# Attention and routed experts on one core: a reordered stage between key folds and logits, with query weights stored in groups

## What was changed

It puts the third key fold ahead of the query vector's row sums, and moves the second batch's transposes, two groups of logits and their splits in the lists of TensorE, ScalarE and VectorE. The four low parts of the first early expert are made ahead of the scatters, and the split of the seventh probability tile ahead of an expert's cast. Five statistics, no longer six, are taken before the first normalisation. The query weights' high and low parts are written feature group by feature group, by ScalarE and GpSimd with strided reads, and TensorE reads 128 neighbouring columns in place of every fourth.

```diff
@@ helpers
+        def in_groups(v):
+            return v.rearrange("p (n q) -> p n q", n=KC)
+        def by_feature(v):
+            return v.rearrange("p (q n) -> p n q", n=KC)
...
-        FIRST = 6
+        FIRST = 5
@@ GpSimd, m over the four halves of query and key weights
-                pool.tensor_tensor(low[:, c, :], raw[m // 2][:, c, :], high[:, c, :], ALU.subtract).then_inc(qk_split, 1)
+                if m < 2:
+                    for k in range(c.start, c.stop):
+                        last = pool.tensor_tensor(in_groups(low[:, k, :]), by_feature(raw[0][:, k, :]),
+                                                  in_groups(high[:, k, :]), ALU.subtract)
+                    last.then_inc(qk_split, 1)
+                else:
+                    pool.tensor_tensor(low[:, c, :], raw[1][:, c, :], high[:, c, :], ALU.subtract).then_inc(qk_split, 1)
@@ GpSimd, scatters
+            for c in range(KC):
+                early_low(0, c)
             pool.wait_ge(zero_in, 48)
             pool.wait_ge(routed, 1)
...
-                if g < 2 * KC:
-                    early_low(g // KC, g % KC)
+                if KC <= g < 2 * KC:
+                    early_low(1, g % KC)
@@ ScalarE, qk_high
-                nc.scalar.copy(high[:, c, :], raw[m // 2][:, c, :]).then_inc(q_hi, 1)
+                if m < 2:
+                    for k in range(c.start, c.stop):
+                        last = nc.scalar.copy(in_groups(high[:, k, :]), by_feature(raw[0][:, k, :]))
+                    last.then_inc(q_hi, 1)
+                else:
+                    nc.scalar.copy(high[:, c, :], raw[1][:, c, :]).then_inc(q_hi, 1)
@@ ScalarE, order of the casts
             fold_high(KC)
+            fold_high(KC + 1)
             act.wait_ge(qk_split, 6)
             hi(GB)
             hi(GB + 1)
-            fold_high(KC + 1)
+            fold_high(KC + 2)
...
             hi(GB + 2)
             hi(GB + 3)
-            fold_high(KC + 2)
+            fold_high(KC + 3)
             normalise(GB + 6)
             normalise(GB + 7)
-            fold_high(KC + 3)
             act.wait_ge(rt_done, 1)
-            for g in range(GB + QB, G):
-                hi(g)
+            hi(GB + 4)
+            hi(GB + 5)
             act.wait_ge(rt_done, 2)
...
             t_hi(0, 0, 0)
+            hi(GB + 6)
+            hi(GB + 7)
+            t_hi(0, 0, 1)
             act.wait_ge(rt_done, 3)
...
-            for n in range(1, KC):
-                t_hi(0, 0, n)
+            t_hi(0, 0, 2)
+            t_hi(0, 0, 3)
...
+            pt_split(6)
             early_high(3)
-            pt_split(6)
@@ VectorE
-            for c in range(FIRST // 2):
-                dve.wait_ge(x_in[c], 16)
-                row_stats(0, 2 * c)
-                last = row_stats(0, 2 * c + 1)
+            for k in range(FIRST):
+                if k % 2 == 0:
+                    dve.wait_ge(x_in[k // 2], 16)
+                last = row_stats(0, k)
...
-                    dve.wait_ge(x_in[FIRST // 2], 16)
+                    dve.wait_ge(x_in[KC - 1], 16)
...
-            fold_low(KC)
             lo(GB)
             lo(GB + 1)
+            fold_low(KC)
             fold_low(KC + 1)
...
-            for g in range(GB + QB, G):
-                lo(g)
+            lo(GB + 4)
+            lo(GB + 5)
...
-            for n in range(KC):
-                t_lo(0, 0, n)
-                if n == 2:
-                    read_logits()
+            t_lo(0, 0, 0)
+            lo(GB + 6)
+            lo(GB + 7)
+            t_lo(0, 0, 1)
+            t_lo(0, 0, 2)
+            read_logits()
+            t_lo(0, 0, 3)
@@ TensorE, fold_keys
-                    last = product(sc[:, n // 2, n % 2, :], every_fourth(wq_h[:, c, :], n), every_fourth(wq_l[:, c, :], n),
-                                   wk_h[:, c, :], wk_l[:, c, :], c == 0, c == KC - 1)
+                    w = slice(n * P, (n + 1) * P)
+                    last = product(sc[:, n // 2, n % 2, :], wq_h[:, c, w], wq_l[:, c, w], wk_h[:, c, :], wk_l[:, c, :], c == 0, c == KC - 1)
@@ TensorE, order
             fold_keys(FOLDS[0])
             fold_keys(FOLDS[1])
+            fold_keys(FOLDS[2])
             sum_rows(0)
             turn(GB)
             turn(GB + 1)
-            fold_keys(FOLDS[2])
+            fold_keys(FOLDS[3])
+            sum_rows(1)
             turn(GB + 2)
             turn(GB + 3)
-            sum_rows(1)
-            fold_keys(FOLDS[3])
             pe.wait_ge(pre_done, 3)
+            pe.wait_ge(fold_l, KC + 1 + FOLDS.index(0))
+            logit_rows(0, 0)
             pe.wait_ge(lo_done, GB + QB)
-            pe.wait_ge(fold_l, KC + 1 + FOLDS.index(2))
             logit_rows(1, 0).then_inc(rt_done, 1)
             turn(GB + QB)
             turn(GB + QB + 1)
-            pe.wait_ge(fold_l, KC + 1 + FOLDS.index(0))
-            logit_rows(0, 0)
-            turn(GB + QB + 2)
-            turn(GB + QB + 3)
             pe.wait_ge(fold_l, KC + 1 + FOLDS.index(1))
             logit_rows(0, 1).then_inc(rt_done, 1)
...
             key_weights(0, 0, 0)
+            turn(GB + QB + 2)
+            turn(GB + QB + 3)
+            key_weights(0, 0, 1)
             pe.wait_ge(lo_done, G)
             logit_rows(1, 1).then_inc(rt_done, 1)
-            key_weights(0, 0, 1)
             key_weights(0, 0, 2)
```

## What the kernel has to compute

```python
def _L0_attn_ref(hidden_states, w_qkv, b_qkv, w_out, b_out):
    qkv = jnp.einsum('bsh,oh->bso', hidden_states, w_qkv) + b_qkv
    q, k, v = jnp.split(qkv, 3, axis=-1)
    scores = jnp.einsum('bqh,bkh->bqk', q, k) / scaling
    probs = jax.nn.softmax(scores, axis=-1)
    context = jnp.einsum('bqk,bkh->bqh', probs, v)
    return jnp.einsum('bsh,oh->bso', context, w_out) + b_out

def _L0_ffn_ref(x, router_w, router_b, expert_w, expert_b, proj_w, proj_b, norm_w):
    logits = jnp.einsum('bsd,de->bse', x, router_w) + router_b
    topk_vals, topk_idx = jax.lax.top_k(logits, TOP_K)          # TOP_K = 2 of 8 experts
    topk_w = jax.nn.softmax(topk_vals, axis=-1)
    full_w = jnp.sum(jax.nn.one_hot(topk_idx, E) * topk_w[..., None], axis=-2)
    h = jnp.einsum('td,edf->etf', xf, expert_w) + expert_b[:, None, :]
    combined = jnp.einsum('etf,te->tf', _silu(h), full_w)
    y = x + jnp.einsum('bsd,df->bsf', combined, proj_w) + proj_b
    rms = jnp.sqrt(jnp.mean(y * y, axis=-1, keepdims=True) + EPS)
    return norm_w * (y / rms)

xn = _layernorm(x)                     # x is (2, 1024, 512) float32
s = _L0_attn_ref(xn, ...)
g = _silu(_L0_ffn_ref(xn, ...))
out = x + s * g
```

## Baseline

| | |
|---|---|
| median of 3 runs | 483.85 us (483.69 to 483.92) |
| the profiled execution's own time | 483.94 us |
| its span | 482.2 us |
| TensorE matmul busy | 471.5 us (98%) |
| VectorE, ScalarE, GpSimd busy | 322.5, 213.2, 222.9 us |
| granted TensorE clock | 0.998 of full speed |
| chain that ended last | TensorE 72%, GpSimd 10%, VectorE 7%, DMA 5%, issue 4% |

### One profiled run, no edit

How to read it: one execution, slowest core, us unless ns; L and a number is a source line. 1 busy time by engine, 2 the same in 40 slices (tenths; PEclk the granted TensorE clock), 3 DMA queues, 4 the chain that set the end, 5 groups by cost and what they waited for, 6 DMA issues and landing times.

```text
span 482.2 us, 7144 instructions
## 1 busy us (share of the span) xinstructions
PE 471.5 (98%) x2148; PEld 390.3 (81%) x2149; DVE 322.5 (67%) x479; ACT 213.2 (44%) x309; POOL 222.9 (46%) x323
## 2 busy tenths in 40 slices
PE   9899889999999999999999999999999999999995
PEld 7778857888888878888888888888888888888884
DVE  3975952776733436888888888753597755857752
ACT  3683463143230263644544445323655451644550
POOL 5687310007887849500400000655577873367234
PEclk9999999999999999999999999999999999999999
DMA  8966999957979599978799655988555864535512
GB/s 311 340 216 246 381 352 407 372 167 254 303 259 342 180 334 294 273 220 269 220 266 270 200 178 187 325 271 299 163 163 166 261 195 155 162 132 171 170 44 86
DMA packets 78190, 115.77 MB, mean 240 GB/s; under 512 B 6656, under 2 KB 36368, under 8 KB 78160
## 3 DMA queue, kind: packets, MB, share of 16 engines
q1 hardware_dynamic: 65072, 79.72, 51.7%
q0 software_dynamic: 6896, 23.36, 13.6%
q10 hardware_dynamic: 6192, 12.32, 7.2%
HBM read 66.09 MB, written 49.28 MB: 239 GB/s over the span
## 4 chain that ended last, share of the span: by engine, by line
PE 72%; POOL 10%; DVE 7%; DMA 5%; issue 4%; ACT 1%; SPq 1%; DVEq 0%; ACTq 0%; POOLq 0%
PE ab L1698 19%; PE ab L1699 19%; PE ab L1700 19%; POOL rows_scratch L819 6%; PE sc L1700 3%; PE sc L1698 3%; PE sc L1699 3%; POOL W L808 3%; DMA xb<-in_x 2%; PE tp L1704 2%; DMA rows_scratch<-xb,pos 1%; PE tp L1733 1%; PE sc L1762 1%; DMA p_scratch<-prob 1%; DMA xs<-p_scratch 1%
## 5 line engine op out<-in xcount | busy, mean ns | idle before, releaser
L836 POOL DMA_INDIRECT y<-y_scratch,pos x32 | 33.1, 1035 | 77.2 <-DMA y_scratch<-yt_so 63.5
L1698 PE MATMUL ab<-W,st_h 128*128 x156 | 60.7, 389 | 0.0
L1699 PE MATMUL ab<-W,st_h 128*128 x156 | 60.7, 389 | 0.0
L1700 PE MATMUL ab<-W,st_l 128*128 x156 | 60.7, 389 | 0.0
L819 POOL DMA_INDIRECT rows_scratch<-xb,pos x32 | 31.5, 983 | 50.6 <-DVEq L1376 42.4
L1698 PE MATMUL sc<-xt_h,t_h 128*128 128x512 f32 x128 | 50.1, 391 | 0.0
L1700 PE MATMUL sc<-xt_h,t_l 128*128 128x512 f32 x128 | 49.9, 390 | 0.0
L1699 PE MATMUL sc<-xt_l,t_h 128*128 128x512 f32 x128 | 49.8, 389 | 0.0
L1094 ACT CAST st_h<-tp 128x512 fp32r<-128x512 f32 x39 | 22.9, 588 | 43.4 <-PE ab L1700 42.5
L1459 DVE TENSOR_REDUCE small<-sc 128x1 f32<-128x1024 f32 x16 | 19.5, 1222 | 25.0 <-PE sc L1700 24.7
L1698 PEld LDWEIGHTS ab<-W,st_h 128*128 128x128 f32 x156 | 29.3, 188 | 6.1
(11 more groups left out here) (290 smaller groups left out, 1233.4 us busy)
## 6 DMA issues: line engine op xcount, KB each, us to landing
rows_scratch<-xn ACTq DMA_DIRECT2D x3, 3328.0 KB, 20.2
xb<-in_expert_w POOLq DMA_DIRECT2D x6, 1024.0 KB
xn<-rows_scratch SPq DMA_DIRECT2D x48, 128.0 KB, 3.0
xg<-rows_scratch SPq DMA_DIRECT2D x44, 128.0 KB
y_scratch<-yt_own SPq DMA_DIRECT2D x20, 256.0 KB, 3.1
y_scratch<-yt_so SPq DMA_DIRECT2D x19, 256.0 KB, 3.0
p_scratch<-prob SPq DMA_DIRECT2D x9, 512.0 KB, 3.3
rows_scratch<-xs SPq DMA_DIRECT2D x16, 256.0 KB, 6.6
```

What stands on the lines that cost most here:

```text
L836: pool.indirect_dma_start(y[:, q, :], None, y_d, bass.IndirectOffsetOnAxis(pos[:, GB * s + p:GB * s + p + 1], 0))\
L1698: nc.tensor.matmul(dst, lh, rh, start=start, stop=False)
L1699: nc.tensor.matmul(dst, lh, rl, start=False, stop=False)
L1700: return nc.tensor.matmul(dst, ll, rh, start=False, stop=stop)
```

## Measured

Run time stayed within half a per cent, down by 0.28%.

The kernel takes 483.15 us (median of 20 runs, 481.92 to 484.17) where the kernel before took 484.40 us in the same comparison (20 runs, 483.69 to 485.75): 0.9972 of it, interval 0.9964 to 0.9980. It is faster by 1.25 us, about half of what was forecast.

What follows compares the result with a forecast made beforehand. TensorE was taken to bound the kernel, busy 471.5 of 482.2 us. Gains of 2.1 (logit group) + 0.2 (first statistics) + 0.3 (splits) - 0.2 (probabilities) = 2.4 us gave 481.4 us, range 480.6 to 482.9.

Steps and rivals of the forecast that it cites:

- What bounds the stage, and what is gained there: Between key folds and logits: one group of eight logit matmuls moved ahead of the 64.3 us wait gains 1.9 to 2.2 us.
- What is given back at the probabilities: Probability tiles passing through DRAM near 95 us may land relatively later, as TensorE arrives earlier: 0.2 us taken off.
- The first statistics: Before the first turn: five statistics in place of six let it start earlier, 0.5 us, mostly ending at the barrier; 0.2 counted.
- Query weights stored in groups: Ahead of the barrier: grouped query weights may make 48 matmuls slightly shorter, counted as nothing.
- The order of the splits near 176 us: ScalarE's split ahead of the expert cast and the expert split ahead of the scatters: 0.3 us together, an estimate.
- the three times that would have made the kernel slower: GpSimd's strided query subtractions at three times 4.78 us, 9.6 us more, would give about 486 us; slower 0.04.

## Afterwards

### Why the predicted gain was too high

The prediction was 481.4 us, 2.4 us faster than the 483.85 us known then; measured were 483.15 us and 1.25 us faster, in the right direction but outside its range (480.6 to 482.9 us) and near half its size. In part the base had moved: in this comparison the kernel before took 484.40 us, 0.55 us more than the figure the sum started from. The gain itself is what the steps below account for. The main cause is that the first probability tile, stored to DRAM behind a backlog of other transfers, came no earlier when TensorE did, which took back 1.2 us of the 1.9 us gained.

**What bounds the stage, and what is gained there: right.** It said that TensorE is the limit, that the router's logits wait for the low parts of two tiles until 64.3 us because of a DMA that frees a row buffer (the barrier, below), and that a group of eight logit matmuls moved ahead of it gains 1.9 to 2.2 us. In the trace after, the matmuls behind the barrier start at 64.30 (64.40 before), and the last folded key weights are ready 1.91 us earlier (84.33 against 86.24).

**What is given back at the probabilities: the step that failed, by size.** It saw that tiles passing through DRAM near 95 us might come late relative to an earlier TensorE, and took off 0.2 us. Measured were 1.2 us: the lead of 1.91 us at the issue of the first probability tile's store was 0.69 us at the first matmul that reads this tile (in attention). This is the main cause of the shortfall. The DMA engines are full until about 95 us in the kernel before, and until about 97 us in the kernel after, the store among the rest. So the store, issued at 93.37 in place of 95.28, landed at 98.8 in place of 98.5. The read-back took 3.5 us in place of 3.0, and the low part of the tile was ready at 107.67 in place of 106.87. TensorE stood idle from 106.69, for 1.0 us, and its next matmul, due at 106.53, started at 107.72; before, the part had been ready 1.5 us ahead of need (108.41). The prediction counted neither these 1.5 us of slack nor the time at which the transfers drain, though both could be read: against a store that cannot land earlier, a lead survives only as far as the slack goes, 1.5 us, and as the part was ready 0.8 us later still, 0.7 us were left. With the 2 MB store of the folded key weights moved out of that backlog, to behind the four probability tiles, the first tile's store took 2.8 us, the wait vanished, and the kernel took 480.83 us, 0.9932 of the kernel before in place of 0.9972; the same move in the kernel before gave 0.9983. The 0.23% more in the kernel after, 1.1 us, is the size of the wait, but the intervals are too wide for the totals to prove it; the traces do. What the store met were transfers of its own queue: from 93.4 to 96.4 us all 642 packets of the trace went through the queue with SyncE's transfers, at a DMA share of 1.04. Whether the store lands earlier when another engine issues it was not tried. The Trainium skill says under DMA: Bandwidth & Descriptors, Issuing engines are not separate DMA queues, that transfers started by different engines interleave on the same 16 DMA engines; over the longer stretch from 60 to 98 us the trace agrees, since three queues took 61, 27 and 14% of the time of these 16 engines.

**The first statistics: small, and by another way than argued.** Five statistics in place of six ahead of the first normalisation were to let TensorE's first transposes (the first turn) start earlier. It counted 0.2 us for them, since the gain would end at the barrier. In this pair of profiles the first turn moved by 0.05 us only (17.81 against 17.86), because the kernel after waited for its input; over the profiles of the kernel after and its four variants it stood at 17.14 to 17.81 (17.53 in the middle), in three kernels with six statistics at 17.86 to 17.97. The matmuls behind the barrier moved along with it (64.30 at 17.81, 63.57 at 17.14), so such a gain isn't absorbed there, though that had been said. The five statistics were not tried alone.

**Query weights stored in groups: right that they bring nothing.** With the old layout alone put back the kernel took 482.96 us, 0.9965 of the kernel before in place of 0.9972, the same within the intervals. The matmuls of the key folds did come closer together, every 0.227 us in place of 0.235 (0.235 again with the old layout), about 0.4 us over 48 of them, and the strided reads were dearer than contiguous ones; this gain and this cost both lie where TensorE waits anyway. GpSimd's subtractions took 6.14 us in place of 4.78, far from the three times that would have made the kernel slower.

**The order of the splits near 176 us: about right, by argument.** The split of the seventh probability tile was put ahead of an expert's cast on ScalarE, and the low parts of an expert's weights ahead of the scatters on GpSimd; 0.3 us were counted for both. TensorE's wait of 0.3 us near 176 us is gone; the lead goes from 0.69 to 1.02 us (176.89 against 175.87). Neither order was tried alone, and the old one doesn't always cost this: in the kernel before with four row loads put off, the low part was ready at 176.06, and TensorE didn't wait for it. With 0.10 us at the barrier, 1.81 more from the logit group, 1.2 lost at the probabilities and 0.3 gained here, the sum is the 1.0 us by which the spans differ.

**What was not foreseen at all:** the logit group ahead of the barrier also breaks up an idle stretch. Put behind the barrier again, with all else as in the kernel after, it left TensorE idle for 3.75 us in one piece; the granted clock was at half from 63 us to nearly 70 us, and the kernel took 485.27 us, 1.0011 of the kernel before in place of 0.9972 (1.9 us more), although attention then waited for nothing. In the kernel before, the idle time of this stage lay in three pieces of 0.5 to 1.5 us, and the granted clock stayed at 1.00.

### What to carry to other kernels

When an engine at its limit is made to arrive earlier, look for the first thing behind it that goes through a transfer, and ask two numbers of the trace: by how much it was early before, and until when the DMA engines are full; a lead beyond the first is lost if the second doesn't move. Then look for bulk transfers in that backlog that are needed late: moving one of 2 MB was worth 0.40% here (0.9932 in place of 0.9972 of the kernel before, part of it a luckier start), where the whole change was worth 0.28%, while moving four loads of 256 KB to just ahead of the next tile's store only moved the wait (1.0000 in place of 0.9972). Merge idle stretches of TensorE with care: pieces of 0.5 to 1.5 us here left the granted clock at 1.00, one of 3.75 us cost 2.5 us more in clock.

### What the runs showed of the hardware

Strided float32 reads from SBUF cost more. ScalarE's casts of the query weights, before (two rows of 512 as one instruction, contiguous) and after (two instructions of 512, every fourth element), and then GpSimd's four subtractions after, of which one operand in two is strided:

```profile
24.69 1.06 ACT L935 CAST t_h<-raw_q 128x1024 fp32r<-128x1024 f32 x1
```

```profile
24.67 2.15 ACT L952 CAST t_h<-raw_q 128x512 fp32r<-128x512 f32 x2
...
30.50 6.14 POOL L798 TENSOR_TENSOR t_l<-raw_q,t_h 128x512 fp32r<-128x512 f32 x4
```

ScalarE went from 1.06 to 2.15 us for the same elements, GpSimd from 4.78 us (two contiguous instructions of 1024) to 6.14 us for all four. On ScalarE the second instruction alone explains little of it, since a contiguous cast of 512 elements (out of PSUM) took 0.58 us; on GpSimd the share of the two more instructions was not measured. The Trainium skill (SBUF — State Buffer, Door 1: The DMA port swizzle) says that SBUF reads are served in lines of 16 bytes and that an access that crosses to a new line pays; here each element lies in a line of its own, and the trace agrees. The price was small for the kernel: with it, the value stage lasted 28.41 us from the first turn to the first fold, without it 28.31.

A store of 512 KB took 2.8 us on idle DMA engines, 3.2 us at the tail of a backlog, 5.4 us inside it, and 7.6 us right behind 1 MB of loads (6.9 us behind the same loads in the kernel before).
